# Weighting expert outputs in the expert stage and summing them in DRAM with accumulating scatters

**Trace summary.** One profiled execution on the slowest core, in us unless ns is written; L12 is line 12 of the kernel. 1 busy time (PEld: TensorE's weight loads), 2 busy tenths in 40 slices (PEclk: granted clock), 3 DMA queues, 4 the chain that ended last, 5 costly groups with the idle time before them and its releaser, 6 DMA issues. The chain is left out here.

```text
span 1151.0 us, 34115 instructions
## 1 busy us (share of the span) xinstructions
PE 1007.9 (88%) x10726; PEld 826.2 (72%) x10727; DVE 800.5 (70%) x2624; ACT 549.9 (48%) x1241; POOL 541.3 (47%) x756
## 2 busy tenths in 40 slices
PE   2499999999999999999997139999999999999481
PEld 1267778778787787787875128888888888898350
DVE  5888888788888888888874146566565665655278
ACT  1266766677667767776663013233332323233152
POOL 4342465565655656656545323343433433332265
PEclk9799999999999999999998559999999999999686
DMA  9657677777676776766750081111111111120594
GB/s 239 171 153 184 168 180 183 167 176 171 180 178 170 177 184 178 177 171 177 171 125 19 7 360 42 52 48 43 55 41 50 50 41 55 46 46 29 134 275 126
DMA packets 133499, 149.62 MB, mean 130 GB/s; under 512 B 39408, under 2 KB 119114, under 8 KB 132296
## 3 DMA queue, kind: packets, MB, share of 16 engines
q1 hardware_dynamic: 124632, 130.48, 44.1%
q0 software_dynamic: 8816, 18.49, 5.4%
HBM read 94.10 MB, written 54.71 MB: 129 GB/s over the span
## 5 line engine op out<-in xcount | busy, mean ns | idle before, releaser
L681 DVE CUSTOM_DVE_ANT_0 sa<-sa,mask_add 112x375 f32<-112x375 f32 x512 | 281.2, 556 | 71.4 <-PE sa L919 64.7
L510 ACT ACTIVATE pt<-sb 125x448 f32<-125x448 f32 x384 | 205.7, 545 | 115.2 <-PE sb L938 113.4
L1353 ACT ACTIVATE g<-hb,b 128x256 f32<-128x256 f32 x280 | 117.3, 470 | 270.4 <-PE hb L1313 270.4
L919 PE MATMUL sa<-stack 96*112 96x375 f16 x512 | 164.7, 332 | 24.3 <-DMA stack<-spill 21.1
L1242 POOL DMA_INDIRECT y<-ys,put_now x70 | 74.4, 1063 | 225.1 <-DVE ys L1455 214.4
L1311 PE MATMUL hb<-xt,w1h 128*128 128x256 f16 x560 | 153.2, 274 | 1.7 <-DVE xt L1434 1.7
L1441 DVE CAST hh<-g 128x512 f16<-128x512 f32 x140 | 59.7, 427 | 135.3 <-ACT g L1353 135.1
L1313 PE MATMUL hb<-xt,w1l 128*128 128x256 f16 x560 | 153.3, 274 | 0.0
L1312 PE MATMUL hb<-xt,w1h 128*128 128x256 f16 x560 | 153.2, 274 | 0.0
L1328 PE MATMUL yb<-w2l,hh 128*128 x560 | 152.7, 273 | 0.0
L1327 PE MATMUL yb<-w2h,hh 128*128 x560 | 152.7, 273 | 0.0
(11 more groups left out here) (243 smaller groups left out, 2374.8 us busy)
## 6 DMA issues: line engine op xcount, KB each, us to landing
stack<-spill SPq DMA_DIRECT2D x192, 149.8 KB, 3.9
w_in<-in_w SPq DMA_DIRECT2D x32, 512.0 KB, 6.3
ct<-in_ctxT SPq DMA_DIRECT2D x32, 375.0 KB, 4.9
spill<-kh SPq DMA_DIRECT2D x64, 187.5 KB, 2.7
w_halves<-w_out SPq DMA_DIRECT2D x32, 256.0 KB, 2.7
spill<-qh SPq DMA_DIRECT2D x64, 112.0 KB, 3.0
y<-y SPq DMA_DIRECT2D x16, 448.0 KB, 11.2
spill<-kl SPq DMA_DIRECT2D x32, 187.5 KB, 3.1
```

What stands on the lines that cost most here:

```text
L510: nc.scalar.activation(pt[0:KC, n, :], sbk[n % NS][0:KC, 0:HG * S], ACT.Exp, scale=SCORE_SCALE).then_inc(b_exp[n], 1)
L681: V.tensor_tensor_reduce(sa[h % NA][0:S, 0:T], sa[h % NA][0:S, 0:T], mask_add[:], 1.0, -3.0e38, ALU.add, ALU.max, top[:, u, h:h + 1]).then ...
L919: MM(sa[h % NA][0:S, 0:T], stack[0:96, u, h // 2, T + q:T + q + S], stack[0:96, u, h // 2, 0:T], start=True, stop=True).then_inc(a_scored[ ...
```

**Old kernel.**

| quantity | value |
|---|---|
| measured time, median of 3 | 1159.73 us (1158.34 to 1160.47) |
| profiled execution, its own time | 1153.04 us |
| its span | 1151.0 us |
| PE / DVE / ACT / POOL busy over the span | 88% / 70% / 48% / 47% |
| first DMA issue of the expert stage | 660.32 us |
| first issue of the final stage | 1079.52 us |
| start of the last load on the chain of waits, and its length | 1103.38 us, 11.28 us |
| start of the last group of VectorE's work | 1144.31 us |
| gathers `xr<-rows`, issue to landing, median | 2.8 us |
| scatters `y<-ys`, issue to landing, median | 2.5 us |
| stores `out<-y`, issue to landing, median | 3.5 us |

**Reference program.**

```python
x = x + xattn(layernorm(x), ctx, ctx, mask, ...)     # B=32, S=112, D=256, 16 heads, 375 keys
h = layernorm(x)                                     # the expert stage's input
logits = h @ router_w.T + router_b
topk_vals, topk_idx = top_k(logits, 2)
topk_w = softmax(topk_vals)
out = zeros_like(h)
for e in range(8):
    cw = sum(where(topk_idx == e, topk_w, 0.0), -1)
    y = gelu(h @ w1[e].T + b1[e]) @ w2[e].T + b2[e]
    out = out + y * cw[:, None]
out = layernorm(out + h, ln_w, ln_b)
x = x + out
```

**Patch.**

- The first row of every DRAM array stays a spare; token (s, b) now lies at row 1 + 32 s + b, so that one position s of all batches is contiguous.
- The attention stage stores the normalised rows twice: to `rows` and, as the starting value, to `total`.
- `run` is kept on all rows. The float32 products that spread it are gone; VectorE adds the counts instead. Two small VectorE products put the difference of the two logits beside the place, and two small GpSimd subtractions write it into `places` in place of a second row number.
- In the expert stage the weight of each place comes from that difference. ScalarE multiplies the outputs of a tile by it, and the scatter adds them into `total` in DRAM. A scatter of one tile waits until those of the tile before have landed.
- The final stage reads `total` alone, in groups of batches, with wider instructions. TensorE is not used in it.
- In the attention stage some twelve instructions or groups of them move by one or two places within an engine's order (the scores of heads against the maxima, the store of the second weights, the normalising steps).

```diff
...
-    row_tiles = rows[1:1 + B * S, :].rearrange("(b s) n -> b s n", b=B)
+    row_tiles, first_total = (a[1:1 + B * S, :].rearrange("(s b) n -> b s n", b=B) for a in (rows, total))
...
+                sp.dma_start(first_total[i - 3], xn2[:, 1 - u, :]).then_inc(n_stored[1 - u], 16)
...
-            nc.gpsimd.tensor_copy(slot[:, u, :], position[:]).then_inc(slotted, 1)
-            nc.gpsimd.tensor_copy(code[:, u], codes[:, :, b, :].rearrange("p n k -> p k n")).then_inc(slotted, 1)
+            nc.gpsimd.tensor_copy(slot[:, u, :], position[:, 0:2]).then_inc(slotted, 1)
+            nc.gpsimd.tensor_copy(code[:, u, :, 0], codes[:, b, :].to_broadcast([S, 2])).then_inc(slotted, 1)
+            for k in range(2):
+                nc.gpsimd.tensor_tensor(code[:, u, k, 1:2].bitcast(F32), position[:, 2 + k:3 + k], position[:, 3 - k:4 - k],
+                                        ALU.subtract).then_inc(slotted, 1)
...
+                reached(dve, counted, i - 5)
+                V.tensor_tensor(prod[:, 2:4, 0, :], pick[:], L[:, i - 5, :].unsqueeze(1).to_broadcast([S, 2, E]), ALU.mult)
+                V.tensor_tensor(prod[:, 0:2, 1, :], pick[:], run[:].unsqueeze(1).to_broadcast([S, 2, E]), ALU.mult)
+                V.tensor_tensor(prod[:, 0:2, 0, :], pick[:], bank["RK"][0:S, 0:E].unsqueeze(1).to_broadcast([S, 2, E]),
                                 ALU.mult).then_inc(prodded, 1)
-                V.tensor_copy(run[:], bank["RK"][0:S, E:2 * E]).then_inc(counted, 1)
             if norm:
                 dve.wait_ge(refined, (i - 3) * 5 + 3)
                 if not isinstance(i, int) or i >= 4:
                     dve.wait_ge(n_made, i - 3)
                 V.tensor_scalar(rstd2[:], newton[:, 1:2], 1.5, first_root[:], ALU.add, ALU.mult).then_inc(refined, 1)
+            if place:
+                dve.wait_ge(prodded, i - 4)
+                reached(dve, slotted, 4 * (i - 5))
+                V.tensor_reduce(position[:].unsqueeze(2), prod[:].rearrange("p k n e -> p k (n e)"), AX.X,
+                                ALU.add).then_inc(positioned, 1)
...
                 for n, weights in enumerate((before, all_ones)):
-                    out = bank["RK"][0:S, n * E:(n + 1) * E]
-                    MM(out, one[:], run[0:1, :], start=True, stop=False)
-                    last = MM(out, weights[:], both[:], start=False, stop=True)
+                    last = MM(bank["RK"][0:S, n * E:(n + 1) * E], weights[:], both[:], start=True, stop=True)
                 last.then_inc(done["RK"], 1)
+            if attend:
+                attend_scores(8)
...
             made = counted(i + 1)
+            if not isinstance(i, int) or i >= 1:
+                added = counted(by_parity(i - 1, 1 - u))
+                pool.wait_ge(loaded, 32)
+                pool.wait_ge(y_stored[1 - u], added)
             pool.wait_ge(loaded, 32)
-            pool.wait_ge(y_out, made)
+            pool.wait_ge(y_weighted, made)
             for s in range(SUB):
-                nc.gpsimd.indirect_dma_start(y, bass.IndirectOffsetOnAxis(ap=put_now[:, u, s:s + 1], axis=0),
-                                             ys[:, u, s, :], None).then_inc(y_stored[u], 16)
+                nc.gpsimd.indirect_dma_start(total, bass.IndirectOffsetOnAxis(ap=put_now[:, u, s:s + 1], axis=0),
+                                             ys[:, u, s, :], None, compute_op=ALU.add).then_inc(y_stored[u], 16)
...
+            if second:
+                if isinstance(i, int) and i == 1:
+                    act.wait_ge(weights_set, 1)
+                act.wait_ge(y_out, i)
+                for s in range(SUB):
+                    at = (i - 1) * SUB + s
+                    last = nc.scalar.mul(ys[:, 1 - u, s, :], ys[:, 1 - u, s, :],
+                                         weight[:, at:at + 1] if isinstance(i, int) else weight[:, bass.ds(at, 1)])
+                last.then_inc(y_weighted, 1)
...
+        raw = listed_raw[0:NB].rearrange("b (p c) -> b c p", c=2)
+        V.tensor_copy(listed_f[0:NB, 0, :], raw[:, 0, :])
+        V.tensor_copy(listed_f[0:NB, 1, :], raw[:, 1, :].bitcast(F32)).then_inc(split, 1)
...
+        tick(V.tensor_copy(put[:], hb[0][:, 0:NB]))
+        tick(V.scalar_tensor_tensor(take[:], put[:], float(B * S), put[:], ALU.is_le, ALU.mult))
...
+        V.tensor_copy(over[:], hb[1][:, 0:NB]).then_inc(listed, 1)
+        dve.wait_ge(listed, 1)
+        V.scalar_tensor_tensor(share[:], over[:], -1.0, over[:], ALU.mult, ALU.max).then_inc(gap, 1)
         dve.wait_ge(expd, 1)
+        V.scalar_tensor_tensor(over[:], over[:], 0.0, share[:], ALU.is_ge, ALU.max)
+        tick(V.tensor_scalar(weight[:], share[:], 1.0, None, ALU.add))
+        tick(V.reciprocal(weight[:], weight[:]))
+        V.tensor_tensor(weight[:], weight[:], over[:], ALU.mult).then_inc(weights_set, 1)
...
+    BY_POOL = (1, 2, 2, 2, 1, 0)
...
```

More of the change, by code:

```diff
@@ L82, in reached, with attention_block @@
         eng.wait_ge(sem, count)
-def attention_block(nc, sems, ctx, t, keep_all, rows, places, w2_halves):
+def attention_block(nc, sems, ctx, t, keep_all, rows, total, places, w2_halves):
     sb = lambda name, shape, dt: ctx.enter_context(nc.sbuf_tensor(name, shape, dt))
@@ L385, in _ @@
         nc.gpsimd.memset(zeros[:], 0.0).then_inc(spread_set, 1)
-        nc.gpsimd.memset(fill[:, :, 0:1], 0).then_inc(spread_set, 1)
-        nc.gpsimd.iota(fill[:, :, 1:2], pattern=[[1, PLACES // S]], base=1 + 2 * B * S,
+        nc.gpsimd.memset(fill[:, :, 1:2], 0).then_inc(spread_set, 1)
+        nc.gpsimd.iota(fill[:, :, 0:1], pattern=[[1, PLACES // S]], base=1 + B * S,
                        channel_multiplier=PLACES // S).then_inc(spread_set, 1)
         nc.gpsimd.memset(all_ones[:], 1.0).then_inc(spread_set, 1)
[L390 to L393, removed]
+        nc.gpsimd.iota(codes[:, :, 0], pattern=[[1, B]], base=1, channel_multiplier=B).then_inc(spread_set, 1)
+        nc.gpsimd.memset(prod[:, 2:4, 1, :], 0.0).then_inc(spread_set, 1)
         def root1(k):
@@ L1133, in expert_steps, with expert_block @@
         edge(i)
-def expert_block(nc, sems, ctx, t, keep, rows, places, y, w2_halves):
+def expert_block(nc, sems, ctx, t, keep, rows, places, total, w2_halves):
     sb = lambda name, shape, dt: ctx.enter_context(nc.sbuf_tensor(name, shape, dt))
@@ L1141, in expert_block @@
     w1h, w1l, w2h, w2l = (keep[n] for n in ("w1h", "w1l", "w2h", "w2l"))
-    L, cw, run, lower, above = (keep[n] for n in ("logits", "cw", "run", "lower", "above"))
+    run, lower, above = (keep[n] for n in ("run", "lower", "above"))
     SUB = TS // P
@@ L1164, in expert_block @@
     past_n = sb("past_n", [1, NT, 1], F32)
-    m = [sb(f"m{k}", [S, B, 1], F32) for k in range(2)]
-    first_at = sb("first_at", [S, B, 1], F32)
+    over = sb("over", [P, NB], F32)
+    share = sb("share", [P, NB], F32)
+    weight = sb("weight", [P, NB], F32)
     xr = sb("xr", [P, 2, SUB, D], F32)
@@ L1193, in expert_block @@
     h_lo = [sem(f"h_lo{k}") for k in range(FP)]
-    y_done, y_out = sem("y_done"), sem("y_out")
+    y_done, y_out, y_weighted, weights_set = (sem(n) for n in ("y_done", "y_out", "y_weighted", "weights_set"))
     y_stored = [sem(f"y_stored{u}") for u in range(2)]
@@ L1459, in _, with combine_block @@
         expert_steps(dve, step)
-def combine_block(nc, sems, ctx, t, keep, rows, y, out):
+def combine_block(nc, sems, ctx, t, keep, total, out):
     sb = lambda name, shape, dt: ctx.enter_context(nc.sbuf_tensor(name, shape, dt))
     sem = sems.new
-    X, cw = keep["X"], keep["cw"]
-    LB = 4
-    EDGES = (0, 4, 9, 15, 21, 28, 32)
+    X = keep["X"]
+    EDGES = (0, 4, 9, 15, 21, 27, 32)
     NG = len(EDGES) - 1
-    BY_POOL = EDGES[2]
-    NZ = 8
-    y0 = sb("y0", [S, B, D], F32)
-    y1 = sb("y1", [S, B, D], F32)
-    xn2 = sb("xn2c", [S, B, D], F32)
+    LAST = NG - 1
+    BY_POOL = (1, 2, 2, 2, 1, 0)
+    z = sb("z", [S, B, D], F32)
     stats = sb("stats3", [S, B, 6], F32)
@@ L1483, in combine_block @@
     ln_w = sb("ln_w", [S, D], F32)
-    ident = sb("ident_c", [S, S], F32)
-    banks = [ctx.enter_context(nc.psum_tensor(f"zb{k}", [S, 512], F32)) for k in range(NZ)]
-    on_pool = range(1, 8, 2)
-    base = [xn2[:, n, :] if n in on_pool else banks[n % NZ][:, 0:D] for n in range(B)]
-    pool_sums = lambda n: sum(b in on_pool for b in range(n + 1))
-    ident_in, final_pool, based_pool = sem("c_ident_in"), sem("c_final_pool"), sem("c_based_pool")
-    loaded, half_set, aggregated, squared, centred = (sem(n) for n in (
-        "c_loaded", "half_set", "aggregated", "squared", "centred"))
@@ L1494, in combine_block @@
-    y0_in, y1_in, xn_in = ([sem(f"{n}{g}") for g in range(B // LB)] for n in ("y0_in", "y1_in", "xn_in"))
-    weighted, based, summed, stated, varied, rooted, refined, normed, scaled, final, stored = (sem("c_" + n) for n in (
-        "weighted", "based", "summed", "stated", "varied", "rooted", "refined", "normed", "scaled", "final", "stored"))
-    block = ctx.enter_context(nc.Block())
```

(43 more changed lines are left out.)

228 lines of the change are left out of this document (55 added, 173 removed).

**Forecast.** The prediction took TensorE to bound the attention and expert stages, and GpSimd the final stage once loads shrink. From 1159.7 us, 13 less for attention, 2 more for expert and 18 less for final gave about 1131 us, range 1119 to 1144.

**Outcome.** Run time stayed within half a per cent, up by 0.5%.

The kernel became slightly slower: 1165.22 us in the median of 19 runs, against 1158.46 us for the kernel before, a ratio of 1.005 (95% interval 1.003 to 1.0069). The forecast was 1131 us, with a range of 1119 to 1144. A later comparison of the same two kernels gave 1161.98 against 1159.84 us, a ratio of 1.0007 (0.997 to 1.0044), so the loss is about half a per cent in the one and none in the other; what has to be explained is where about 30 us of expected gain went.

The account below looks back on a forecast made before the run.

Parts of the forecast that it names:

- Attention stage, forecast 13 us less: Attention stage: some 14 us saved over 32 steps, with 1 us taken off for added work.
- the count's passes: Attention steps: four float32 TensorE passes spreading the count, 0.77 us; without them about 0.45 us less in each of 32 steps.
- fit beside TensorE: Attention stage: added VectorE products, GpSimd subtractions and second store of 112 KB run beside TensorE, 1 us taken off.
- The reordering: Attention step: how much of TensorE's gap the new order really closes, named the likeliest error, without a size.
- Expert stage, forecast 2 us more: Expert stage: adding scatters and ScalarE's weighting fit within tiles of about 11 us; only the last tile pays, about 2 us.
- The strongest rival: Expert stage: adding scatters take over 11 us a tile's pair, 2 us more in each of 35, about 1200 us; slower: 0.04.
- The tail: End of the expert stage: the last tile's weighting and a slower last landing cost about 2 us.
- Final stage, forecast 18 us less: Final stage: a third of the load bytes, GpSimd becomes the limit, about 53 us in place of 71.5.
- the 38 us that had been summed for it: Final stage, GpSimd: 32 scalings of 0.771 us, 8 additions of 0.722 us and 7.4 us of roots.
- The last load that the prediction counted: Final stage of the kernel before: the last load lands at 1114.7 us, in a stage that waits for loads first.
- Weights out of the routing part: Expert stage, ahead of the tiles: VectorE's weights lay in the shadow of the gather, so their going brings nothing.

**Why the prediction was wrong.**

**The main cause.** The kernel didn't get faster because the new order of the attention steps issues two scatters of 112 writes of 8 bytes (the list of places) just ahead of and among the three loads that bring the first half of a batch's keys and queries back from DRAM into the on-chip buffer that TensorE reads, the stack. With those scatters and the VectorE sum that releases them put back to their old places, and all else changed, the kernel took 1134.47 us against 1161.98 us unchanged on the same chip and 1159.84 us before. In the two profiled executions the attention stage is 23.0 us shorter with them back (644.7 against 667.7), and the rest equal. Of these 23.0 us TensorE's waits for the stack make 15.1 (35.3 against 20.2). Moving them alone, in the otherwise old order, took the kernel from 1143.99 to 1174.23 us (on two chips, on which the kernel before took 1158.68 and 1159.84 us). The median time of the loads to landing went from 3.1 to 4.6 us by that move, and TensorE's waits for the stack from 25.0 to 47.8 us. With the first scatter issued 0.8 us behind the first load, 5 of the three loads' 384 packets took over 0.3 us each; with it 0.6 us ahead, 19 or 20 did (means per step, the kernels on one chip).

**Attention stage, forecast 13 us less, measured 8.4 more.** This is the step that failed: of the 36 us between forecast and the profiled difference it makes 21, the expert stage 9 and the final stage 6. It had three parts.
- That TensorE is the limit and the count's passes cost it time was right, and undersized. The prediction took 0.45 us a step; with the count alone changed an undisturbed step fell from 17.73 to 17.05 us, 0.68 us, and the kernel by 14 us to 1144.60. The two products that stay take 0.12 us of TensorE's order (338.88 to 339.00 in one step) where 0.3 had been estimated.
- That the added VectorE products, GpSimd subtractions and second store "fit beside TensorE", for 1 us, held as far as the runs show. With all of them in, and only the scatters of places put back, attention ended at 644.7 us, 15.6 before that of the kernel before, and the kernel took 1134.47 us. That this is close to the forecast of 1131 is in part luck: the undersized gain of the count makes up for some of what the later stages fell short.
- The reordering was named only as a doubt about how much of TensorE's gap closes, with no term of its own. It decided the sign: with the whole old order back, and all else changed, the kernel took 1143.99 us. What the prediction left out is the way of keys and queries from TensorE to DRAM and back, which took nearly the whole step. TensorE was busy for 457.63 of 460 us before, and so no wait showed how little was left. In a step of the kernel before, the three first-half loads were issued from 407.92 us, the third some 0.85 us later, and TensorE wanted them at 413.73: 5.0 us for a landing that took at most 4.0. In the kernel after the same distance, from 342.65 + 0.85 to the 347.47 us at which TensorE began to wait, is 4.0 us; with the scatters back it is 3.9 (332.05 + 0.85 to 336.81), and with landings of at most 3.9 us TensorE waited for these loads only once. So the shorter step uses up the slack, and the early scatters turn it into waits: a load that is later than that is paid in full, since the projections for the next round trip stand behind the wait.

The second store of the normalised rows was suspected too, and is cleared: with it taken out of the attention steps they still took until 675.3 us.

The Trainium skill ("DMA: Bandwidth & Descriptors", Specifications) says that transfers need 512 bytes each to run at line rate, with a read-modify-write below. By that rule the 8-byte rows of the list are dear for their size. The traces agree in part: these scatters, 0.9 KB each, take 4.3 us, median, to land, against 2.5 us for the 128 KB scatters in the expert stage of the kernel before, but there the DMA engines are far less busy (0.15 against 0.74 of the time). The scatters don't hold up the loads by filling the DMA engines: in the kernel after their packets, 16 of 56 bytes for each, took 14 ns each on the average. Why single packets of the loads behind them then take 1.6 us (the longest of a step, median) stays open, as no run changed the size of the writes or their target.

**Expert stage, forecast 2 us more, measured 11.3 more.** The adding scatters were expected to hide under a tile of 11 us, and for the tiles they nearly do: 369.5 us from first to last bias addition, against 366.5. The strongest rival, that a pair takes over 11 us, didn't come true. The tail was undersized. With scatters that overwrite in place of add, the stage was 9.2 us shorter, 5.0 of them behind the last bias addition, where the last tile's weighting, its wait for the tile before, two issues of 1.62 us (median) and a later landing all stand in line: 15.2 us, where the kernel before has 8.4 and overwriting with the same wait and weighting 10.2. The remaining 2.1 us of the 11.3 fall to what that run kept, the weighting and the wait above all; they weren't parted.

**Final stage, forecast 18 us less, measured 12.5 less.** Right in kind: reading one array took most of the loads off the path (7.35 us of them are left on the chain that ends last). It took 59 us and not 53. GpSimd's own work was even less than the 38 us that had been summed for it (18.3 + 6.5 + 7.4 = 32.2), but its wider instructions stop VectorE. The timeline of the kernel after shows it; no run narrowed them:

```profile
1126.82 3.42 POOL L1535 TENSOR_TENSOR z<-z,ln_w 112x1536 f32<-112x1536 f32 x1 [2.30 <-ACT z L1523]
1127.07 3.19 DVE L1568 TENSOR_SCALAR ve<-mv 112x6 f32<-112x6 f32 x1
```

An addition on six elements begins 0.25 us behind a GpSimd product of 3.42 us, and ends with it, 3.19 us later. There are six such additions, 1.84 us each, mean, against 0.225 us before: 9.7 us more in all (6 x 1.615), all on the chain that ends last but for one of 0.17 us. The last load that the prediction counted, landing at 1114.7 us, was the last on that chain and not the last of all (another was issued at 1113.62); nothing in the sum hangs on it. The prediction had summed GpSimd's work and taken VectorE's for free beside it. The Trainium skill ("SBUF — State Buffer", SBUF: two separate sides) calls the port pair that VectorE and GpSimd share an exclusive lock, held for a whole instruction. By that rule a VectorE instruction that needs the pair waits for the rest of the GpSimd instruction, and the trace agrees (3.19 us of 3.42).

**Weights out of the routing part, forecast no gain.** Right: from the stage's first issue to its first bias addition it is 45.8 us, against 44.3 before.

**What to carry to other kernels.**

An engine that is busy for 99% of a stage hides how close the next limit is: ahead of a change that shortens its step, measure the round trip that must fit into one step (here 3.1 us of landing, behind the stores to DRAM and the issue) and its slack, and treat everything that the change puts near those loads, scatters of a few bytes above all, as on the path. Test a new order of instructions apart from the rest of a change, and then move by move: here one move cost 27 us, and the others together cost nothing (1134.47 us with only that one undone, 1143.99 with all undone). Moves act on one another, though: with another of them alone undone, that of the 256 KB store of the second weights, the kernel was 5% slower than before, and in its steps the loads came behind both scatters. With wide instructions on GpSimd, keep VectorE's small links of a chain away from their start, or keep the instructions short.

**What the runs showed of the hardware that was not expected.**

- A scatter that adds costs GpSimd 1.62 us to issue 128 rows of 1 KB against 1.00 us for one that overwrites, and lands in 3.9 us against 2.4.
- Two scatters of 112 times 8 bytes, issued some 1.4 us earlier, made loads of 150 KB behind them land in 4.6 us against 3.1 (medians), at most 6.0 against 4.9. Of the 384 packets of three such loads 24 took over 0.3 us each, against 5, and the longest one of a step took 1.9 us against 0.4 (median), though the scatters' own packets took 13 to 16 ns, mean.
- A VectorE addition on 112 x 5 or 112 x 6 elements took up to 3.3 us beside a GpSimd product on 112 x 1536, against 0.225 us, mean, in the kernel before, whose GpSimd products are on 112 x 256.
- The same kernel differs by chip: the kernel before took 1158 to 1160 us in three comparisons and 1181 us in the fourth.
